# Cross-attention's key mask as a 97th row of the packed queries and keys

## The diff under test

The key mask of cross-attention, as 0 or -1e30, becomes row 96 of the packed k, and row 96 of the packed q is filled with ones, so that the scores matmul of 97 rows adds it. Transfers write these rows: the ones, and the mask rows of items 12 and 13, at a `mask.ca0` entry after head 56, and the mask rows of items 14 and 15 each directly before the twelve transfers of the item. The factor 1/sqrt(32) goes into wq and its bias: ScalarE rounds the scaled weights, and VectorE computes both low parts with a fused multiply and subtract (`*q6`, `*q7`; GpSimd computed them before). The maximum of a head of cross-attention is one reduction over both halves of the queries, without a mask, a scale or a write back to PSUM. The conversions of the mask to 128 partitions for cross-attention are gone; self-attention is as it was.

```diff
+SCORE_SCALE = 32.0 ** -0.5
...
-s47 a43 mask.sa1 e46 +q6 inv9 +k6 wo8.1 e47 v10a a44 t45 t46
+s47 a43 mask.sa1 e46 *q6 inv9 +k6 wo8.1 e47 v10a a44 t45 t46
...
-s52 e51 t49 t50 e52 wo9.1 +q7
+s52 e51 t49 t50 e52 wo9.1 *q7
...
-s56
+s56 mask.ca0
...
-s63 *k7 a58 e62 e63 mask.ca0 wo10.0 a59 t60 +wo6 e64
+s63 *k7 a58 e62 e63 wo10.0 a59 t60 +wo6 e64
...
-s79 t76 rep13 wo12.0 +w2.0 a75 wo12.1 mask.ca1 e78 e79
+s79 t76 rep13 wo12.0 +w2.0 a75 wo12.1 e78 e79
...
+SCALED = {("q", UNIT[i]) for i in range(NI) if ITEMS[i][0] == CA}
+MASK_ROW = 96
+CA0 = [layer for layer, _, _ in ITEMS].index(CA)
...
+        ones = sb("ones", [P, P])
...
-            def load_mask(layer, b):
-                if layer == SA:
+            def load_mask(b):
+
+                if b < B:
                     sp.dma_start(mask_raw[:, :, :], mask_qk[b, 0].rearrange("(t p) k -> p t k", p=P)).then_inc(s_m, 16)
                 else:
-                    sp.dma_start(mask_raw[:, 0, :], mask_k[b, 0, 0].partition_broadcast(P)).then_inc(s_m, 16)
+                    sp.dma_start(mask_raw[MASK_ROW:MASK_ROW + 1, 0:B, :], mask_k[:, 0, 0].unsqueeze(0)).then_inc(s_m, 16)
+
+            def load_mask_row(i):
+
+                row = slice(MASK_ROW, MASK_ROW + 1)
+                src = mask_raw[row, ITEMS[i][2], :].bitcast(F32).unsqueeze(1).to_broadcast([1, 8, S])
+                sp.dma_start(pack_view(i)[row, 1, :, :].bitcast(F32), src).then_inc(s_mask_row[i % 2], 16)
 
...
-            masks = [(SA, 0), (SA, 1), (CA, 0), (CA, 1)]
...
-                    load_mask(*masks.pop(0))
-                elif e[0] == "mask" and masks:
-                    sp.wait_ge(s_mask, 4 - len(masks))
-                    load_mask(*masks.pop(0))
+                    load_mask(0)
+                elif e[:2] == ("mask", SA):
+                    sp.wait_ge(s_mask, e[2] + 1)
+                    load_mask(e[2] + 1)
+                elif e[:2] == ("mask", CA):
+                    sp.wait_ge(s_one, 1)
+                    wait_from(sp, s_scores, G0[CA0 - 4])
+                    one_row = ones[MASK_ROW:MASK_ROW + 1, :].unsqueeze(1).to_broadcast([1, 8 * S // P, P])
+                    for n in range(2):
+                        into = pack[MASK_ROW:MASK_ROW + 1, n, 0:8 * S].bitcast(F32)
+                        sp.dma_start(into.rearrange("p (m t) -> p m t", t=P), one_row).then_inc(s_one_row, 16)
+                    sp.wait_ge(s_mask, B + 1)
+                    load_mask_row(CA0)
+                    load_mask_row(CA0 + 1)
...
+                    if i >= CA0 + 2:
+                        load_mask_row(i)
...
+                rows = MASK_ROW + 1 if layer == CA else MASK_ROW
+                if j == 0 and layer == CA:
+                    pe.wait_ge(s_one_row, 32)
+                    pe.wait_ge(s_mask_row[i % 2], 16 * (1 + (i - CA0) // 2))
...
-                    mm = pe.matmul(into, pk[0:96, 0, slot, t * P:(t + 1) * P], pk[0:96, 1, slot, :],
+                    mm = pe.matmul(into, pk[0:rows, 0, slot, t * P:(t + 1) * P], pk[0:rows, 1, slot, :],
                                    start=True, stop=True)
...
-                    ins = act.activation(hi[:, rest], raw[:, rest], ACT.Copy)
+                    ins = act.activation(hi[:, rest], raw[:, rest], ACT.Copy,
+                                         scale=SCORE_SCALE if name in SCALED else 1.0)
...
+                    if layer == CA:
+                        act.wait_ge(s_bias, 1)
...
-                        act.wait_ge(s_mask, 2 * B)
+                        for n in range(2):
+                            act.wait_ge(s_mask_row[n], 16 * B)
...
-                                         scale=rstd[:, b, t:t + 1] if layer == L0 else -1.0,
+                                         scale=rstd[:, b, t:t + 1] if layer == L0 else -1.0 if layer == SA else 1.0,
...
-                ins = eng.tensor_tensor(lo[:, rest], raw[:, rest], hi[:, rest], ALU.subtract)
+                if name in SCALED:
+                    ins = eng.scalar_tensor_tensor(out=lo[:, rest], in0=raw[:, rest], in1=hi[:, rest], op0=ALU.mult,
+                                                   scalar=SCORE_SCALE, op1=ALU.subtract)
+                else:
+                    ins = eng.tensor_tensor(lo[:, rest], raw[:, rest], hi[:, rest], ALU.subtract)
...
+            pool.memset(ones[:, :], 1.0).then_inc(s_one, 1)
...
-            def convert_mask(layer, b):
-                n = 2 * (layer - SA) + b
-                dve.wait_ge(s_m, 16 * (n + 1))
-                wait_from(dve, s_max, G0[8 + 2 * n])
-                mt = TB if layer == SA else 1
-                dve.tensor_scalar(mask_add[:, 0:mt, :], mask_raw[:, 0:mt, :], 0.0, MASKED, ALU.is_equal,
+            def convert_mask(b):
+                dve.wait_ge(s_m, 16 * (b + 1))
+                if b == 0:
+                    q_bias = cols_sb[:, COL_BIAS[(CA, "q")]:COL_BIAS[(CA, "q")] + KC]
+                    dve.tensor_scalar(q_bias, q_bias, SCORE_SCALE, None, ALU.mult).then_inc(s_bias, 1)
+                wait_from(dve, s_max, G0[8 + 2 * b])
+                dve.tensor_scalar(mask_add[:, :, :], mask_raw[:, :, :], 0.0, MASKED, ALU.is_equal,
                                   ALU.mult).then_inc(s_mask, 1)
-                dve.wait_ge(s_mask, n + 1)
+                dve.wait_ge(s_mask, b + 1)
+
+            def convert_mask_row():
+
+                dve.wait_ge(s_m, 16 * (B + 1))
+                row = mask_raw[MASK_ROW:MASK_ROW + 1, 0:B, :]
+                dve.tensor_scalar(row.bitcast(F32R), row, 0.0, MASKED, ALU.is_equal, ALU.mult).then_inc(s_mask, 1)
 
...
+                if layer == CA:
+                    dve.tensor_reduce(neg_max[:, hb, :], two(bank), AX.X, ALU.max, negate=True).then_inc(s_max, 1)
+                    return
                 for t in range(TB):
 
                     part = bank[:, t * S:(t + 1) * S]
-                    ins = dve.tensor_tensor_reduce(out=part, in0=part, in1=mask_add[:, t if layer == SA else 0, :],
-                                                   scale=-float(HEAD[layer]) ** -0.5, scalar=3e38, op0=ALU.add,
+                    ins = dve.tensor_tensor_reduce(out=part, in0=part, in1=mask_add[:, t, :],
+                                                   scale=-SCORE_SCALE, scalar=3e38, op0=ALU.add,
                                                    op1=ALU.min, accum_out=neg_max[:, hb, t:t + 1])
...
-                elif e[0] == "mask":
-                    convert_mask(e[1], e[2])
+                elif e[:2] == ("mask", SA):
+                    convert_mask(e[2])
+                elif e[:2] == ("mask", CA):
+                    convert_mask_row()
```

More of the change, by code:

```diff
@@ L433, in decoder @@
         s_mask = sem("s_mask")
+        s_mask_row = [sem(f"s_mask_row{n}") for n in range(2)]
+        s_one = sem("s_one")
+        s_one_row = sem("s_one_row")
+        s_bias = sem("s_bias")
         s_sumsq = sem("s_sumsq")
```

## What the kernel has to compute

```python
def _L0_xattn_ref(hidden_states, key_value_states, wq, wk, wv, wo, norm_w):   # 16 heads of 64, D_MODEL 512
    normed = hidden_states * jax.lax.rsqrt(mean(square(hidden_states)) + 1e-6) * norm_w
    q, k, v = split_heads(normed @ wq), split_heads(kv @ wk), split_heads(kv @ wv)
    attn = softmax(einsum('bhqd,bhkd->bhqk', q, k))
    return hidden_states + (attn @ v) @ wo

def _mha(q_in, kv_in, mask, wq, bq, wk, bk, wv, bv, wo, bo):                  # 16 heads of 32
    q, k, v = _linear(q_in, wq, bq), _linear(kv_in, wk, bk), _linear(kv_in, wv, bv)
    scores = jnp.einsum('bhqd,bhkd->bhqk', q, k) / jnp.sqrt(32)
    scores = jnp.where(mask == 0, -1000000000.0, scores)
    attn = jax.nn.softmax(scores, axis=-1)
    return _linear(attn @ v, wo, bo)

def _L1_xattn_ref(tgt, enc_output, src_mask, tgt_mask, ...):
    x = _layernorm(tgt + _mha(tgt, tgt, tgt_mask, ...sa...), ln1_g, ln1_b)
    x = _layernorm(x + _mha(x, enc_output, src_mask, ...ca...), ln2_g, ln2_b)
    return _layernorm(x + _linear(relu(_linear(x, ffn_w1, ffn_b1)), ffn_w2, ffn_b2), ln3_g, ln3_b)

x = _L0_xattn_ref(x, ctx, ...)              # x and ctx: 16 x 256 x 512, float32
return _L1_xattn_ref(x, ctx, key_mask, query_key_mask, ...)
```

## Where the time went without the edit

| | us |
|---|---|
| time, median of 3 | 435.27 (435.04 to 436.05) |
| profiled execution | 439.15, span of its slowest core 437.4 |
| busy over the span: TensorE / VectorE / ScalarE / GpSimd | 421.4 / 334.2 / 303.1 / 122.9 |
| VectorE, masked maxima (L1209) | 51.5 in 128 instructions |
| TensorE waited for the packing transfers | 0.8, once |

### One profiled run, no edit

One profiled execution on the slowest core, in us unless ns is written; L12 is line 12 of the kernel. 1 busy time (PEld: TensorE's weight loads), 2 busy tenths in 40 slices (PEclk: granted clock), 3 DMA queues, 4 the chain that ended last, 5 costly groups with the idle time before them and its releaser, 6 DMA issues.

```text
span 437.4 us, 9123 instructions; the slowest of 8 cores (431.7 to 437.4 us)
## 1 busy us (share of the span) xinstructions
PE 421.4 (96%) x3190; PEld 395.7 (90%) x3190; DVE 334.2 (76%) x777; ACT 303.1 (69%) x776; POOL 122.9 (28%) x163
## 2 busy tenths in 40 slices
PE   8898999999999999999999999999989999999993
PEld 8898999999998999999999999889889889999893
DVE  2689776878878888888999889989998665545037
ACT  4668776687866689798878886989799854332240
POOL 0225222000210227044062074324472322505000
PEclk9989999999999999999999999999999999999999
DMA  7822512151321066616470639046470641000002
GB/s 229 293 107 102 189 52 94 30 188 49 108 87 50 1 168 194 145 49 141 164 191 1 142 85 250 21 107 182 114 227 24 190 147 50 0 2 1 0 8 89
DMA packets 18029, 46.75 MB, mean 107 GB/s; under 512 B 2752, under 2 KB 3520, under 8 KB 17984
## 3 DMA queue, kind: packets, MB, share of 16 engines
q1 hardware_dynamic: 17984, 46.17, 36.0%
HBM read 32.53 MB, written 1.05 MB: 77 GB/s over the span
## 4 chain that ended last, share of the span: by engine, by line
PE 76%; DVE 12%; DMA 5%; issue 2%; ACT 2%; SPq 2%; DVEq 0%; ACTq 0%
PE job L286 45%; PE out L830 8%; PE probsT L660 7%; PE scores L286 5%; PE probsT L286 4%; DMA rows_sb<-in_acts 3%; PE scores L785 3%; PE scores L807 2%; PE job L660 2%; DVE pT_lo L1222 2%; DVE scores L1209 2%; DMA pack<-nat 2%; SPq L645 1%; DVE nat L1154 1%; ACT probs L966 1%
## 5 line engine op out<-in xcount | busy, mean ns | idle before, releaser
L286 PE MATMUL job<-region,ring 128*128 128x256 f32 x960 | 127.3, 287 | 2.2 <-DVE region L1035 2.0
L286 PEld LDWEIGHTS job<-region,ring 128*128 128x128 f32 x960 | 120.2, 193 | 3.6 <-issue 1.5
L1045 POOL TENSOR_TENSOR ring<-stage,ring 128x1024 fp32r<-128x1024 f32 x25 | 60.3, 2422 | 74.0 <-ACT ring L902 74.0
L1222 DVE TENSOR_TENSOR pT_lo<-probsT,pT_hi 128x512 fp32r<-128x512 f32 x96 | 64.9, 684 | 9.3 <-ACT pT_hi L975 8.5
L975 ACT ACTIVATE pT_hi<-probsT 128x512 fp32r<-128x512 f32 x96 | 56.8, 601 | 16.6 <-PE probsT L660 8.5
L966 ACT ACTIVATE probs<-scores,neg_max 128x256 f32<-128x256 f32 x128 | 59.6, 477 | 6.3 <-DVE neg_max L1209 4.4
L660 PE MATMUL probsT<-ident,probs 128*128 128x128 f32 x384 | 56.3, 273 | 0.0
L830 PE MATMUL out<-pT_hi,region 128*128 128x256 f32 x192 | 52.2, 297 | 3.2 <-DVE pT_lo L1222 3.2
L1209 DVE CUSTOM_DVE_ANT_0 scores<-scores,mask_add 128x256 f32<-128x256 f32 x128 | 51.5, 443 | 0.1
L1081 POOL COPY inv_rep<-inv_sum 128x512 f32<-128x512 f32 x16 | 12.8, 799 | 137.9 <-DVE inv_sum L1218 117.9
L286 PE MATMUL job<-ring,region 128*128 128x256 f32 x384 | 51.2, 285 | 0.0
(11 more groups left out here) (146 smaller groups left out, 737.9 us busy)
## 6 DMA issues: line engine op xcount, KB each, us to landing
stage<-in_w SPq DMA_DIRECT2D x47, 512.0 KB, 3.7
pack<-nat SPq DMA_DIRECT2D x96, 128.0 KB, 2.4
rows_sb<-in_rows SPq DMA_DIRECT2D x3, 768.0 KB, 6.7
stage<-in_acts SPq DMA_DIRECT2D x4, 512.0 KB, 4.2
rows_sb<-in_acts SPq DMA_DIRECT2D x2, 512.0 KB, 11.9
x<-in_x SPq DMA_DIRECT2D x2, 512.0 KB, 12.4
out<-x SPq DMA_DIRECT2D x4, 256.0 KB, 2.0
rows_sb<-in_w SPq DMA_DIRECT2D x1, 512.0 KB, 9.7
```

Source lines behind the costliest of these rows:

```text
L286: mm = pe.matmul(out, lhs[a], rhs[b], start=first and n == 0, stop=last and n == 2)
L1045: ins = eng.tensor_tensor(lo[:, rest], raw[:, rest], hi[:, rest], ALU.subtract)
L1222: dve.tensor_tensor(pT[1][:, g % 2, :, :], two(probsT_ps[g % 2]), pT[0][:, g % 2, :, :], ALU.subtract).then_inc(s_pT_lo, 1)
```

## A guess before measuring

VectorE was taken as the limit in two cross-attention stretches, at 265 and 300 us, with TensorE full in between. The terms, -1.8 - 0.3 + 0.4 + 0.6 = -1.1 us, gave 434.2 us, range 432.6 to 435.7.

## On the chip

Change in run time: +1.4%.

| kernel | median us | ratio to the kernel before, 95% interval |
|---|---|---|
| before | 435.15 | |
| changed | 441.85 | 1.0135 (1.0110 to 1.0160) |

What follows compares the result with a forecast made beforehand.

Steps and rivals of the forecast that it cites:

- the saving: Cross-attention maxima: one instruction per head saves about 0.11 us of VectorE; 16 heads in two stretches give 1.8 us.
- Most of it is absorbed: End of self-attention: two wq roundings moved to VectorE, 1.2 us or more each, cost only 0.4 us.
- One more issue of the SyncE queue: Mask row's transfer ahead of an item's twelve: 0.6 us on the path at 291 us, where item 14's scores wait.
- Item 15 has slack: Cross-attention's last item: its extra mask-row transfer was given no cost, as were the earlier rows.
- 0.3 us for earlier exponentials: Cross-attention: exponentials can start some 0.2 us earlier, which helps only where they are waited for; 0.3 us saved.
- A 97th row costs TensorE nothing: Scores matmul of cross-attention: the added mask row was claimed to have no cost that can be priced.
- The other side that the forecast named: Extra issue counts for both late items, both roundings in full: 1.2 + 2.4 against 1.8 us; 437.1 us; slower: 0.18.

## Review

### Why the prediction was wrong

The forecast was 434.2 us, 0.2% faster, and the changed kernel took 441.85 us, a ratio of 1.0135 (1.0110 to 1.0160), or 5.9 us slower by that ratio. The main cause is work that the change put into VectorE's order near the end of self-attention, a stretch where TensorE has no slack behind VectorE: two instructions there, ahead of heads 53 and 58, cost 4.3 us (self-attention has heads 32 to 63). The rest is 1.5 us of extra waiting for the packing transfers, about 1.0 us of it for the change's own two issues, and the saving that should have paid for all of it did not arrive. Losses at a head are read below from the start of its first exponential against the kernel before, as the median of the eight cores in one execution.

- **The mask row's conversion was left out of the sum, and it is the largest term, 2.6 us.** The forecast spoke of the mask row as a transfer only. Converting it from integers to 0 or -1e30 is one instruction of VectorE on one partition, placed after head 56, 0.42 us by itself, but it took 2.0 us, because GpSimd's residual add of 2.4 us was running: the conversion ended 0.3 us after the add on every core. TensorE waited 2.01 us, and on six cores its granted clock fell to 0.66 to 0.73 behind that: the two cores that kept 1.00 took 4.5 us from head 57 to head 58, the six 4.7 to 5.6 us, and before the change it was 2.8 us. With the add alone moved to a place where GpSimd is idle, the conversion took 0.42 us, the loss shrank to 0.6 us, the clock stayed at 1.00, and the kernel took 440.06 us, 1.0096 of the kernel before. The Trainium skill, "SBUF — State Buffer", section "SBUF: two separate sides", says that VectorE and GpSimd share one pair of ports as an exclusive lock, held for a whole instruction by whichever starts first, when VectorE is in a mode that uses two ports; the traces agree, with 2.02 us, 2.57 us and 0.42 us for the same instruction by how much of the add it met.
- **"Most of it is absorbed", 0.4 us for two roundings of wq on VectorE, was mis-sized: 1.7 us.** The first one, near head 47, was absorbed (no loss up to head 52). The second stands ahead of the maxima of head 53 and adds its 1.23 us and 0.47 us of waiting for ScalarE in full. A busy share of 90% was read as slack of 10%; where in the order the slack lies was not asked. With that rounding back on GpSimd (and its factor 1/sqrt(32) left out) head 53 was at -0.2 us against the kernel before, not at +1.5 us; the time hardly moved, a ratio of 1.0125, because the conversion then met all of the add and other waits grew.
- **One more issue of the SyncE queue was put at 0.6 us, for item 14 alone, since "Item 15 has slack"; the two measured 0.7 us and 0.3 us.** Items 14 and 15 are the last two of cross-attention, and each has a mask row's issue ahead of the twelve that pack its q and k. The issue takes 0.73 us. With the two mask rows issued before the queue waits for the item's projections, the loss at item 14 (head 80) went from 0.7 us to 0.0. At item 15 (head 87) the loss was 0.8 us, and it has two parts. Cores on which a 16 KB fetch of program instructions falls late in the item's twelve issues take 6.02 us from head 86 to head 87 in kernels without the extra issue directly ahead and 6.32 to 6.48 us with it, so on such cores the issue is 0.3 us. Where the fetch falls on the third to fifth issue, as on five cores of the changed kernel, they take 6.76 to 8.19 us, and 6.33 to 7.14 us without the extra issue. That the fetch is the cause is read from this agreement on all 64 cores of eight kernels; no edit moved it alone.
- **The saving, 16 heads x 0.11 = 1.8 us on the path and 0.3 us for earlier exponentials, failed; the measured gain is none.** The saving per head on VectorE is real: 681 ns for one instruction instead of two of 441 ns with their read-outs. But the kernel before with the short maxima alone, mask and scale left out, took 1.0008 (0.9997 to 1.0020) of its time. VectorE at 19.9 of 21 us busy looked like the limit, yet it also waits its turn in a chain that does not get shorter, GpSimd's small operations for the layer norm's reciprocal root. Before the change VectorE did not wait for them at 271 us, with the short maxima it came early and waited 0.30 us, and a lead of 0.4 us at head 71 was 0.1 us at head 73. A lead of 0.3 us at head 65 was gone at head 66 too, and what ended that one is not shown.
- **"A 97th row costs TensorE nothing" held:** 305 ns against 307 ns for a matmul of 96 rows.

By the heads' starts the terms are 1.7 + 2.6 + 0.7 + 0.8 = 5.8 us, against 5.6 us in the spans of the median cores and 5.9 us by the ratio. With the three costs taken out together (the residual add moved, the second rounding back on GpSimd without its factor, the mask rows issued before the wait) the kernel took 437.74 us, 1.0052 (1.0034 to 1.0071). So 3.6 us of the 5.9 us are shown by an edit to the time, and in the 2.3 us left the trace shows the conversion's own time (0.65 us), a loss at head 87 (about 0.9 us), and a wait for the last store that is 1.1 us longer (in all three kernels with the rounding back on GpSimd; the changed kernel does not have it), less a lead of 0.3 us. Both go with where a fetch of program instructions falls: early in item 15's issues on six cores, and 1.8 us behind the last store's issue on all eight. Why they fall there stays open.

The other side that the forecast named, 437.1 us with both issues and both roundings in full, put 3.6 us where 1.7 and 1.0 us were measured and was still 4.8 us short: it had no term for the conversion, and it kept the 1.8 us saved.

### What to carry to other kernels

Price what a change adds at the place in the engine's order where it stands: which instruction comes after it, and who waits for that one. A busy share says nothing about this; 0.42 us on VectorE cost TensorE 0.6 us at two different places, and an engine that is 95% busy gave nothing back when 0.1 us a head was taken off it. For a small SBUF-to-SBUF instruction on VectorE also look at what GpSimd runs at that moment, since its time may be that of GpSimd's instruction. And before a difference of some tenths of a us behind a queue's issues is put down to an edit, look in each core's trace where the instruction fetches fall.

### What the runs showed of the hardware

- One instruction on one partition with 512 elements took 0.42 us alone, and 2.02 us and 2.57 us beside a GpSimd add of 2.4 us that had started first. The same operation on 128 partitions took 0.42 us in the kernel before. The Trainium skill, "VectorE: DVE Perf Modes", section "The perf-mode tier table", gives float32 `tensor_scalar` in SBUF a double rate and `tensor_tensor` none; the 0.42 us against 0.68 us for a 512-wide `tensor_tensor` agree with that.
- It also goes the other way. While VectorE ran a layer-norm instruction with two SBUF inputs, GpSimd's small operations of 0.20 us took 0.60 to 0.65 us (timeline of GpSimd, maxima alone, core 1):

```profile
267.14 0.20 POOL L298 TENSOR_TENSOR ntmp<-rs 128x2 f32<-128x2 f32 x1
...
267.42 0.65 POOL L299 TENSOR_TENSOR ntmp<-ntmp,ve 128x2 f32<-128x2 f32 x1
268.15 0.60 POOL L300 TENSOR_SCALAR ntmp<-ntmp 128x2 f32<-128x2 f32 x1
```

- A single wait of TensorE of 2.0 us, on all eight cores of the changed kernel, was followed on six by a granted clock of 0.66 to 0.73 in the stretch from 230 to 235 us, and on two by no fall. With waits of 0.81 us there, as before the change, the clock stayed at 1.00 on all eight.
- One of the twelve issues of item 15 took 1.09 us, not 0.59 us, while a 16 KB fetch of instructions ran, and the transfer then took 2.90 us from issue to landing, not 2.35 us. With an 8 KB fetch 1.8 us behind the last store's issue the wait for that store was 2.1 to 2.85 us, against 1.7 to 1.8 us without.
- The mask row's transfer, 8 KB into one partition, occupied the SyncE queue for 0.73 us at its issue, more than the 0.59 us of a packing transfer of 128 KB.
